# The two ends of a pipelined layer stack, worked two sequences at a time

**Profile.** The page is one execution under the profiler, slowest core; times in us unless marked ns, Lnnn a source line. Parts: engine busy times, 40 slices in busy tenths (PEclk is TensorE's granted clock), DMA queues, the critical chain, the costliest instruction groups (busy, mean ns, idle before and its releaser), DMA issues.

```text
span 1073.9 us, 19047 instructions
## 1 busy us (share of the span) xinstructions
PE 1003.1 (93%) x7274; PEld 725.9 (68%) x7274; DVE 878.2 (82%) x1650; ACT 579.1 (54%) x1418; POOL 864.8 (81%) x970
## 2 busy tenths in 40 slices
PE   3779899999999999999999999999999999999783
PEld 2545576676768677776767677776767676666572
DVE  4659989879889897988889897988889888968721
ACT  3555546474655646475655646475655646453322
POOL 1346998798989989898989989898988968888752
PEclk9789999999999999999999999999999999999986
DMA  7000000000000100000000100000000000000000
GB/s 267 2 20 1 20 2 20 21 20 21 20 21 2 40 2 20 21 21 20 21 20 2 36 5 21 21 21 20 21 21 1 28 13 2 20 2 20 1 21 20
DMA packets 20068, 24.12 MB, mean 22 GB/s; under 512 B 1693, under 2 KB 18698, under 8 KB 19850
## 3 DMA queue, kind: packets, MB, share of 16 engines
q1 hardware_dynamic: 19978, 22.91, 6.4%
HBM read 14.52 MB, written 8.39 MB: 21 GB/s over the span
## 4 chain that ended last, share of the span: by engine, by line
PE 81%; DVE 8%; ACT 4%; POOL 3%; issue 2%; DMA 1%; SPq 1%; POOLq 0%; DVEq 0%
PE qkv_ps L372 34%; PE acc L448 15%; PE tp L440 9%; PE acc L424 7%; PE tp L381 5%; PE acc L396 4%; PE tp L406 3%; DVE QK L2596 2%; DVE SC L2603 2%; PE acc L432 1%; PE acc L455 1%; DMA PV<-in_w_qkvT 1%; PE tp L388 1%; SPq L288 1%; POOL PV L1919 1%
## 5 line engine op out<-in xcount | busy, mean ns | idle before, releaser
L1919 POOL TENSOR_TENSOR PV<-V,PR 128x1536 f32<-128x1536 f32 x128 | 353.1, 2765 | 18.2 <-DVE PR L2620 18.2
L2596 DVE TENSOR_TENSOR QK<-K,qkv_ps 128x1536 f32<-128x1536 f32 x128 | 220.3, 1744 | 25.9 <-PE qkv_ps L372 24.7
L2603 DVE TENSOR_REDUCE SC<-QK 128x24 f32<-128x1536 f32 x128 | 221.4, 1740 | 0.2
L1927 POOL TENSOR_TENSOR PV<-PV 128x512 f32<-128x512 f32 x128 | 162.5, 1274 | 2.9
L372 PE MATMUL qkv_ps<-W_HI,DHI 128*128 128x512 f16 x384 | 145.6, 379 | 4.5 <-ACT K L1188 1.7
L372 PE MATMUL qkv_ps<-W_HI,DLO 128*128 128x512 f16 x384 | 145.5, 379 | 0.0
L372 PE MATMUL qkv_ps<-W_LO,DHI 128*128 128x512 f16 x384 | 145.5, 379 | 0.0
L448 PE MATMUL acc<-W_OUT_HI,OT_HI 128*128 128x256 f16 x512 | 139.6, 273 | 0.9 <-DVE X L2564 0.9
L448 PE MATMUL acc<-W_OUT_HI,OT_LO 128*128 128x256 f16 x512 | 139.6, 273 | 0.0
L448 PE MATMUL acc<-W_OUT_LO,OT_HI 128*128 128x256 f16 x512 | 139.6, 273 | 0.0
L440 PE MATMUL tp<-identity,PV 128*128 128x128 f32 x1024 | 134.3, 277 | 3.4 <-DVE rest L2545 1.9
(11 more groups left out here) (150 smaller groups left out, 2217.9 us busy)
## 6 DMA issues: line engine op xcount, KB each, us to landing
X<-in_x SPq DMA_DIRECT2D x16, 512.0 KB, 3.6
out_x<-X SPq DMA_DIRECT2D x16, 512.0 KB, 2.9
PV<-in_w_qkvT SPq DMA_DIRECT2D x3, 1024.0 KB, 11.8
FFN<-in_w_v SPq DMA_DIRECT2D x1, 1024.0 KB, 5.2
V<-in_w_outT SPq DMA_DIRECT2D x1, 768.0 KB, 6.8
W_FFN<-in_w_ffnT SPq DMA_DIRECT2D x1, 335.0 KB, 3.4
WO_A<-in_o_wT SPq DMA_DIRECT2D x1, 256.0 KB, 2.7
V<-in_w_outT SPq DMA_DIRECT2D x1, 256.0 KB, 7.7
```

Of the source, the lines that this page charges most:

```text
L1919: pool.tensor_tensor(PV[:, i, :, :].rearrange("p j (g d) -> p j g d", g=HH), V[h][:, :, :].rearrange("p j (g d) -> p j g d", g=HH), PR[h][ ...
L1927: pool.tensor_tensor(PV[:, i, 1, :], PV[:, i, 1, :], PV[:, i, 2, :], ALU.add).then_inc(pv_added[h], 1)
L2596: dve.tensor_tensor(QK[i % 2][:, :, :], K[h][:, :, :], qkv_ps[QKV_BANK[g]][:, None, :].broadcast_to([P, NKEY, FH]), ALU.mult).then_inc(qkv ...
L2603: summed[i % 2] = mark(dve.tensor_reduce(SC[h][:, i, 1:4, :], QK[i % 2][:, :, :].rearrange("p j (g d) -> p j g d", g=HH), AX.X, ALU.add))
```

**Starting point.**

| | before |
|---|---|
| median of 3 runs | 1074.98 us (1074.93 to 1075.01) |
| the profiled execution's own time | 1075.68 us |
| its span in the trace | 1073.9 us |
| TensorE (PE) busy | 1003.1 us, 93% |
| VectorE (DVE) busy | 878.2 us, 82% |
| GpSimd (POOL) busy | 864.8 us, 81% |
| ScalarE (ACT) busy | 579.1 us, 54% |
| mean granted TensorE clock | 0.976 |

**Computes.**

```python
x = x + attn_a(layernorm(x))     # S = lam*S + k v^T scanned along the tokens, o = q S, RMS norm, @ o_w.T
x = x + ffn(layernorm(x))
x = x + attn_b(layernorm(x))     # q, k, v = 16 heads of 64; scores over axis 1
x = x + ffn(layernorm(x))        # the same weights again

def ffn(x):
    base = x @ W.T
    proj = l2norm(x @ Wp.T + bp)
    lw = softmax(proj @ l2norm(sim) * exp(min(temp, CLAMP_MAX)))
    ret = where(arange(E) == argmax(lw), lw, 0)      # one of 4 low-rank experts, ranks 1, 2, 4, 8
    return base + sum(ret[e] * (x @ Wd[e].T) @ Wu[e].T for e in range(4))
```

**Modification.** Helpers that worked on the four sequences get bounds `a` and `z`. Block 0's steps up to attn_b's inputs, and block 15's second feed-forward from the output projection on, are issued as two calls, for sequences 0 to 1 and 2 to 3. In `tp` a half's transposes lie in one bank for both feature chunks, instead of one bank per chunk for all sequences. The first load is split in two, the last store too. The last four `pv` (block 15, second half of the heads) move from GpSimd to VectorE, without `add_last_key`; `o_transposes` then sums three parts. `first_slots` and `last_slots` are ordered anew on every engine: some of the head's weight work (`high_weights`, `low_weights`, `value_0_weights`) stands later. In `slot` the order stays; semaphore counts grow by one for block 0's extra half, and there are three further waits.

```diff
+        tps = tp[:, :, :].rearrange("p h (c q n) -> p h c q n", c=ND, q=S // 2)
@@ sync
-            load(0)
+            for a in range(0, S, 2):
+                sp.dma_start(X[0][:, a:a + 2, :], x[a:a + 2, 0:P, :].rearrange("s t f -> t s f")
+                             ).then_inc(x_first[a // 2], 16)
...
                 sp.wait_ge(ffn_added[1], 16)
-                store(15)
+                store(15, 0, 2)
+                sp.wait_ge(ffn_added[1], 17)
+                store(15, 2, 4)
@@ tensor
-            def transposes(src, done):
+            def transposes(src, done, a=0, z=S):
-                for s in range(S):
+                for s in range(a, z):
                     for c in range(ND):
-                        mm = pe.transpose(tp[:, c, s * P:(s + 1) * P], src[:, s, c * P:(c + 1) * P],
+                        mm = pe.transpose(tps[:, s // 2, c, s % 2, :], src[:, s, c * P:(c + 1) * P],
                                           identity[:, :])
...
-            def o_transposes(h, i):
+            def o_transposes(h, i, n=NKEY - 1):
                 for q in range(NF // 2):
-                    for j in range(NKEY - 1):
+                    for j in range(n):
...
@@ tensor, first_slots
                 router_weights()
-                value_0_weights(0)
                 pe.wait_ge(ln_rows[1], 1)
-                transposes(XN, ln_T[1])
+                transposes(XN, ln_T[1], 0, 2)
                 pe.wait_ge(xT_ready[0], 1)
                 pe.wait_ge(ffn_ready, 1)
-                rest(0)
+                rest(0, 0, 2)
+                pe.wait_ge(ln_rows[1], 2)
+                transposes(XN, ln_T[1], 2, 4)
+                base(0, 0, 2)
+                pe.wait_ge(xT_ready[0], 2)
+                rest(0, 2, 4)
+                base(0, 2, 4)
...
+                value_0_weights(0)
@@ tensor, last_slots
-                o_transposes(1, 0)
-                pe.wait_ge(pv_added[1], 62)
-                o_transposes(1, 1)
+                pe.wait_ge(pv_done[1], 61)
+                o_transposes(1, 0, NKEY)
+                pe.wait_ge(oT_kept[0], 64)
+                o_transposes(1, 1, NKEY)
...
                 pe.wait_ge(ln_rows[3], 16)
-                transposes(XN3, ln_T[3])
+                transposes(XN3, ln_T[3], 0, 2)
                 pe.wait_ge(xT_ready[1], 16)
-                rest(1)
-                base(1)
+                rest(1, 0, 2)
+                pe.wait_ge(ln_rows[3], 17)
+                transposes(XN3, ln_T[3], 2, 4)
+                pe.wait_ge(xT_ready[1], 17)
+                rest(1, 2, 4)
                 pe.wait_ge(hg_ready[1], 16)
-                gate_T(1)
+                gate_T(1, 0, 2)
+                base(1, 0, 2)
                 pe.wait_ge(hgT_kept[1], 16)
-                up(1)
+                up(1, 0, 2)
+                base(1, 2, 4)
+                pe.wait_ge(hg_ready[1], 17)
+                gate_T(1, 2, 4)
+                pe.wait_ge(hgT_kept[1], 17)
+                up(1, 2, 4)
@@ vector, first_slots
+                dve.wait_ge(ln_T[0], 1)
+                scan(0, 2)
+                dve.wait_ge(ln_T[0], 2)
+                scan(2, 4)
                 ffn_weights()
-                dve.wait_ge(ln_T[0], 1)
-                scan()
-                low_weights(0)
                 dve.wait_ge(squares_totalled, 1)
-                mean_square()
+                mean_square(0, 2)
                 sim_norms()
                 dve.wait_ge(rms_ready, 1)
-                add_attn_a(0, X[0])
+                add_attn_a(1, X[0], 0, 2)
+                mean_square(2, 4)
...
@@ vector, last_slots
+                pv(1, 0)
+                pv(1, 1)
...
-                add_attn_b(15, R[1])
+                add_attn_b(15, 16, R[1], 0, 2)
...
+                add_attn_b(15, 17, R[1], 2, 4)
```

More of the change, by code:

```diff
@@ L174, in token_mixer_stack @@
         weights_ready = sem("weights_ready")
+        x_first = [sem(f"x_first{a}") for a in range(2)]
         x_loaded = [sem(f"x_loaded{b}") for b in range(2)]
@@ L398, in project, with rest @@
                 mm.then_inc(projected, 1)
-            def rest(k):
-                for s in range(S):
+            def rest(k, a=0, z=S):
+                for s in range(a, z):
                     n = 0
@@ L409, in rest, with gate_T @@
                 mm.then_inc(rest_done[k], 1)
-            def gate_T(k):
-                for s in range(S):
-                    mm = pe.matmul(tp[0:3 * UP, 0, s * P:(s + 1) * P],
+            def gate_T(k, a=0, z=S):
+                for s in range(a, z):
+                    mm = pe.matmul(tp[0:3 * UP, a // 2, (s - a) * P:(s - a + 1) * P],
                                    hg3[k][:, s, :, :].rearrange("p a r -> p (a r)"), identity16[:, :],
@@ L416, in gate_T, with base @@
                 mm.then_inc(hgT_done[k], 1)
-            def base(k):
-                for s in range(S):
+            def base(k, a=0, z=S):
+                for s in range(a, z):
                     n = 0
@@ L427, in base, with up @@
                 mm.then_inc(base_done[k], 1)
-            def up(k):
-                for s in range(S):
+            def up(k, a=0, z=S):
+                for s in range(a, z):
                     mm = pe.matmul(acc[:, s, :], hgT[:, s * P:(s + 1) * P], W_UP[:, :],
@@ L482, in first_slots @@
-                gate_T(0)
+                pe.wait_ge(scanned, 3)
+                gate_T(0, 0, 2)
                 pe.wait_ge(hgT_kept[0], 1)
-                up(0)
-                value_0_weights(1)
[L486 to L493, removed]
+                up(0, 0, 2)
@@ new lines, in first_slots @@
+                pe.wait_ge(hg_ready[0], 2)
+                gate_T(0, 2, 4)
+                pe.wait_ge(squares_summed, 3)
+                sum_squares()
+                pe.wait_ge(hgT_kept[0], 2)
+                up(0, 2, 4)
+                pe.wait_ge(ffn_added[0], 2)
+                project()
+                pe.wait_ge(ln_rows[2], 1)
+                pe.wait_ge(ms_ready, 3)
+                transposes(XN, ln_T[2], 0, 2)
+                pe.wait_ge(ln_rows[2], 2)
+                transposes(XN, ln_T[2], 2, 4)
@@ L501, in first_slots @@
+                transposes(XN, ln_T[1])
                 pe.wait_ge(qkv_kept[1], 1)
                 qkv_group(0, 0)
[L503 to L510, removed]
+                pe.wait_ge(qkv_kept[2], 1)
+                qkv_group(0, 11)
@@ L511, in first_slots @@
+                pe.wait_ge(xT_ready[0], 3)
+                rest(0)
+                pe.wait_ge(xl_ready, 2)
+                pe.wait_ge(qkv_kept[11], 1)
+                qkv_group(0, 5)
                 pe.wait_ge(qkv_kept[4], 1)
@@ L581, in first_slots @@
                 o_transposes(1, 0)
+                pe.wait_ge(qkv_kept[4], 2)
+                qkv_group(1, 10)
+                pe.wait_ge(qkv_kept[3], 2)
+                qkv_group(1, 12)
+                pe.wait_ge(ln_rows[1], 4)
+                pe.wait_ge(oT_kept[1], 1)
+                transposes(XN, ln_T[1])
+                pe.wait_ge(qkv_kept[10], 2)
+                qkv_group(1, 19)
+                qkv_group(1, 5)
+                pe.wait_ge(xT_ready[0], 4)
+                rest(0)
@@ L582, in first_slots @@
+                value_of_key_0()
+                pe.wait_ge(pv_added[1], 2)
+                pe.wait_ge(rest_kept[0], 4)
+                o_transposes(1, 1)
+                qkv_group(1, 7)
+                pe.wait_ge(pv_added[1], 3)
+                o_transposes(1, 2)
                 pe.wait_ge(qkv_kept[12], 2)
                 qkv_group(1, 15)
-                pe.wait_ge(oT_kept[1], 1)
-                transposes(XN, ln_T[1])
+                pe.wait_ge(oT_kept[1], 3)
+                transposes(XN, ln_T[0])
@@ L950, in last_slots @@
-                qkv_group(14, 11)
-                qkv_group(14, 8)
-                qkv_group(14, 1)
+                qkv_group(13, 19)
+                pe.wait_ge(ln_rows[3], 13)
+                pe.wait_ge(ms_ready, 17)
+                transposes(XN3, ln_T[3])
+                pe.wait_ge(dl_ready, 16)
+                qkv_group(14, 1)
+                pe.wait_ge(qkv_kept[16], 14)
+                qkv_group(14, 2)
+                pe.wait_ge(qkv_kept[1], 15)
+                qkv_group(14, 0)
@@ L1233, in residual @@
-            def residual(xa, r):
-                for s in range(S):
-                    a = act.activation(r[:, s, :], xa[:, s, :], ACT.Identity,
+                i.then_inc(ln_rows[2], 1)
+            def residual(xa, r, a=0, z=S):
+                for s in range(a, z):
+                    i = act.activation(r[:, s, :], xa[:, s, :], ACT.Identity,
                                        scale=R1P[:, s:s + 1], bias=NR2[:, 0, s:s + 1])
-                a.then_inc(res_scaled, 1)
-            def keep_xlT():
+                i.then_inc(res_scaled, 1)
@@ L1255, in first_slots @@
                 act.wait_ge(ln_scale[0], 1)
-                rows(X[0], XN, 0)
+                rows(X[0], XN, 0, 0, 2)
```

(269 more changed lines are left out.)

2068 lines of the change are left out of this document (959 added, 1109 removed).

**Estimate beforehand.** The prediction took TensorE to bound the kernel between its ends, so time could move only at the ends: 1074.98 - 9 (head) - 8 (tail halves) - 1 (products on VectorE) = about 1057 us, range 1050 to 1066.

**Effect.** New time over old: 0.9955, so close to no change.

| | before | after |
|---|---|---|
| median | 1074.99 us (6 runs, 1074.23 to 1076.81) | 1070.45 us (6 runs, 1069.63 to 1071.34) |
| ratio after to before | | 0.9955, 95% interval 0.9943 to 0.9968 |
| span of the profiled execution | 1073.9 us | 1069.2 us |
| TensorE, VectorE, GpSimd, ScalarE busy | 1003.1, 878.2, 864.8, 579.1 us | 1007.3, 895.8, 865.7, 582.7 us |
| mean granted TensorE clock | 0.976 | 0.979 |

The account below looks back on a forecast made before the run.

Parts of the forecast that it names:

- The tail: Kernel's end, after the last output product: a half of the sequences that starts last needs some 8 us less.
- The products on VectorE: Last slots: four products leave GpSimd, block 14's gate comes earlier, extra transposes take back most; 1 us net gain.
- The head: Kernel's start, up to block 0's first qkv group: shorter, overlapped chains in halves; gain kept 9 us.
- The first qkv group: Block 0, kernel's start: expected to start some 14 us earlier than its 68.53 us before the change.
- the first addition: Block 0, kernel's start: goes before the weight splitting instead of behind it, worth about 4 us.
- the next limit: Behind block 0's first qkv group: VectorE limits next and, with merely moved work, cuts 14 us earlier to 9 us kept.
- The rival that the forecast named: First and last slots: doubled fixed costs and halves waiting leave TensorE gaps; ends lose 4 us, 1079 us; chance of slower 0.04.

**Why the prediction was right or wrong.**

The main cause of the measured outcome: the two ends work against each other. With the changed tail alone (block 15's halves, the four products on VectorE, the new order of the last slots) the kernel takes 0.9912 of the time before, 9.5 us less. With the changed head alone (block 0's halves and the new order of the first slots) it takes 1.0038, 4.1 us more. That adds up to 5.4 us less; the change gave 4.5 by the medians and 4.8 by the ratio. TensorE's clock behind two new gaps in the head is worth as much as the head loses: with both filled by products that nobody reads, the changed kernel takes 0.9915.

- **The tail was forecast to win 8 us in its halves: right.** From the last output product to the end of the last addition the kernel took 24.6 us before and takes 16.1 now (1050.52 to 1066.61 us), 8.5 us less; what follows, with a last store of half the size, is another 0.7 us shorter. The reason holds too: that chain had nothing beside it, and most of its steps scale with the number of sequences. But some of the match is luck. Before, three steps of TensorE in this chain ran at the lower clock (1.98, 1.88 and 1.05 us, where the same steps take 1.11, 0.91 and 0.45 us elsewhere in that trace), and now two half-sized ones do (1.13 and 1.03 us, beside 0.60 and 0.64 for the other half). By an estimate from these rows, about 1.5 of the 8.5 us is clock (granted 0.66 over this stretch before, 0.79 now), which the forecast did not count.
- **The products on VectorE were forecast at 1 us net: not settled.** With them put back on GpSimd the kernel took 0.9961 of the time before, beside 0.9956; intervals of this width cannot tell 0.5 us from nothing and do not rule out the forecast. The trace shows two costs that work against the move: while VectorE's first two products ran, two small steps of the gate on GpSimd took 1.81 and 1.61 us instead of 0.22, and the third key made the first transposes 24 products instead of 16. From block 5's first addition to the end, single profiled executions took 602.5 us with the products on GpSimd, and 600.0 and 601.4 us with them on VectorE.
- **The head was forecast to win 9 us: wrong, and this is the step that failed.** It lost 4.1 us instead. This has three parts.
  - The first qkv group was to start 14 us earlier; it starts 4.4 us earlier (64.14 us, before 68.53). The forecast was right that the first addition would no longer stand behind the weight splitting: it begins at 17.67 us, 9 us earlier. But the chain from there to the qkv group became longer, 46.5 us instead of 41.8, though it works in halves. The trace shows what stretched it. VectorE's queue waits for block 1's load until 28.37 us and works its statistics before it takes block 0's router input at 30.38 us. The weight splitting, now placed later, holds two of GpSimd's router steps (2.34 and 2.10 us; each takes 0.20 us for the other half). The projection of block 1 takes 6.11 us on TensorE ahead of block 0's transposes; in the kernel before it took 5.33 us behind block 0's transposes, where ScalarE's steps that need those transposes ran beside it. A copy on ScalarE (W_VO) that frees a bank stands behind other work, and TensorE waits 4.6 us for it. These are read from the trace; none was undone by itself.
  - The lead of 4.4 us did not last. VectorE begins its first score product at 74.01 us, before it was 74.79, and it sets the pace of this stretch. (Part of this is the clock, below: with the gaps filled it begins at 71.77 us.) With two qkv groups moved ahead into a gap of 3.8 us, the kernel took the same 0.9955, and a gap of 3.8 us stood a little later, waiting for VectorE. The forecast named VectorE as the next limit, but of 14 us it took only 5 off for it and for moved work; of 4.4 us, 0.8 were left at VectorE's first product.
  - The clock was left out of the sum altogether. Behind a gap of 4.6 us TensorE's first products run at 1.2 GHz (0.43 us from one to the next instead of 0.22), and again from 98.3 us, behind the gap of 3.8 us; the granted clock is 0.89 from 60 to 75 us and 0.97 from 75 to 100, and 1.00 in both with the two gaps filled. These two falls agree with the Trainium skill, "TensorE: Matmul & The Clock Gate", section "What's actually happening", where the clock of the array is set by how busy it has been lately. With the gaps filled the kernel took 0.9915 of the time before, 4.3 us less than the changed kernel. That makes up for all that the new head lost: the change is then as fast as its tail alone (0.9912). It does not make the head a gain; of the 9 us forecast, none is there even then.

  Counted in the profiled execution, from the first qkv group to block 5's first addition, the lead of 4.4 us and the delay of 5.3 us are 9.7 us that the changed kernel takes longer. TensorE is idle for 11.2 us there instead of 7.9. It runs 10.2 us of its work at the lower clock, in stretches from 64.2, 98.3 and 231.5 us, which costs 5.1 us; before, it runs none there. The other 1.3 us are work that this stretch did not hold before. So idle time and added work, 4.6 us, use up the lead, and the clock makes the delay.
- **The rival that the forecast named, gaps on TensorE left by the new order, came true at the head alone.** It was priced at 4 us lost, for both ends together, and given a chance of 0.04 for slower. That the head lost 4.1 us is a chance match: the rival priced no clock, and the tail won.

Left open: how much of the 4.1 us the head would lose on executions in which the clock falls elsewhere (the stretch from 231.5 us, behind a gap of only 1.25 us, is missing in a second profile of the same code, and why is not known), which of the four delays in the chain would give most if it were undone, and what filling gaps ahead of the first qkv group would give in either kernel.

**What to carry to other kernels.**

Work in halves pays where a serial chain runs with nothing behind it, as at a kernel's end; at the start it pays only as far as the next engine in line can take the work earlier, so find that engine's first big instruction in both traces before you count the lead. In a queue written by hand, each piece of side work (a load's statistics, weight splitting, a copy that frees a bank) must be looked at for which chain it now stands in front of. And price TensorE's gaps twice: once as idle time, and once as the slower products that follow.

**What the runs showed of the hardware that was not expected.**

A small GpSimd instruction can be held for as long as a VectorE instruction beside it runs. In the changed head (timeline):

```profile
33.02 2.34 POOL L1969 TENSOR_TENSOR lg<-rest,ni 128x8 f32<-128x8 f32 x1
33.02 2.28 DVE L2577 SCALAR_TENSOR_TENSOR W_LO<-PV,W_HI 128x2048 f16<-128x2048 f32 x1
...
36.41 0.20 POOL L1969 TENSOR_TENSOR lg<-rest,ni 128x8 f32<-128x8 f32 x1
```

The same step takes 0.20 us for the other half, when VectorE is not splitting weights. W_LO ends at 35.30 us and the held step at 35.36. In the tail, two gate steps that took 1.81 and 1.61 us beside VectorE's products with the values took 0.22 us each once these products were back on GpSimd. This agrees with the Trainium skill, "SBUF — State Buffer", section "SBUF: two separate sides": VectorE and GpSimd share a pair of ports, which a VectorE instruction with two inputs in SBUF keeps for its whole length, against a GpSimd instruction that reads SBUF. Both inputs of W_LO, and of the four products, lie in SBUF.

Filling two gaps of TensorE with products that nobody reads made a kernel faster, by 4.3 us of 1070. And the same code had block 5's addition at 469.17 us in one execution and at 467.37 in another, with the stretches at the lower clock in other places: 16 products around 231 us took 5.39 us in the first and 3.70 in the second, behind gaps of 1.25 and 1.24 us.
